# A sixteen-head attention chain on eight cores: mask row in the key stack, paired weighing, and score bursts ahead of later projections

**Profile.** One profiled execution on the slowest core, in us unless ns is written; L12 is line 12 of the kernel. 1 busy time (PEld: TensorE's weight loads), 2 busy tenths in 40 slices (PEclk: granted clock), 3 DMA queues, 4 the chain that ended last, 5 costly groups with the idle time before them and its releaser, 6 DMA issues.

```text
span 213.1 us, 3607 instructions; the slowest of 8 cores (210.0 to 213.1 us)
## 1 busy us (share of the span) xinstructions
PE 187.1 (88%) x1258; PEld 146.1 (69%) x1258; DVE 115.4 (54%) x342; ACT 103.5 (49%) x293; POOL 30.2 (14%) x44
## 2 busy tenths in 40 slices
PE   6697999998969999999977999869698997799883
PEld 2596855555769979998965889756366744587852
DVE  3155976664440137948995667643993249833021
ACT  0363887761457245373161464513858129924710
POOL 4224000071000000346683000000000200000000
PEclk9999999999999999999999999988859999999999
DMA  4934599999910047000000000000000000000000
GB/s 98 241 109 111 144 205 288 294 305 349 353 53 3 0 138 255 5 3 2 0 0 0 3 0 0 3 0 0 2 0 3 0 0 3 2 0 3 0 0 25
DMA packets 5488, 15.98 MB, mean 75 GB/s; under 512 B 960, under 2 KB 3264, under 8 KB 4704
## 3 DMA queue, kind: packets, MB, share of 16 engines
q1 hardware_dynamic: 5472, 15.76, 24.9%
HBM read 15.04 MB, written 0.72 MB: 74 GB/s over the span
## 4 chain that ended last, share of the span: by engine, by line
PE 65%; DVE 13%; ACT 7%; DMA 6%; issue 5%; SPq 1%; POOL 1%; DVEq 0%; POOLq 0%; ACTq 0%
PE bank L705 26%; PE bank L868 10%; PE bank L848 6%; ACT AREA L1135 4%; PE bank L712 3%; DMA W<-wts 3%; PE bank L827 2%; PE bank L839 2%; PE bank L673 2%; PE bank L920 2%; PE bank L966 2%; DMA KST<-split_dram 2%; DVE SP L1487 2%; PE bank L803 2%; DVE bank L1480 1%
## 5 line engine op out<-in xcount | busy, mean ns | idle before, releaser
L1135 ACT ACTIVATE AREA<-AREA,NM 128x256 f32<-128x256 f32 x64 | 31.8, 500 | 12.4 <-DVE NM L1388 12.3
L705 PE MATMUL bank<-AREA,W 128*128 128x128 f32 x288 | 35.0, 278 | 1.3 <-ACT AREA L1146 0.7
L705 PEld LDWEIGHTS bank<-AREA,W 128*128 128x128 f32 x288 | 33.2, 192 | 2.8 <-DVE AREA L1412 1.0
L848 PE MATMUL bank<-CON,AREA 128*128 128x128 f32 x128 | 21.1, 291 | 5.4 <-ACT AREA L1135 5.4
L868 PE MATMUL bank<-AREA,VP 128*32 128x128 f32 (+1 forms) x192 | 25.2, 324 | 0.7 <-DVE AREA L1397 0.7
L848 PEld LDWEIGHTS bank<-CON,AREA 128*128 128x128 f32 x128 | 15.0, 148 | 12.4 <-issue 12.2
L705 PE MATMUL bank<-Y,W 128*128 128x128 f32 (+1 forms) x120 | 17.6, 301 | 2.4 <-DVE Y L1353 2.0
L705 PEld LDWEIGHTS bank<-Y,W 128*128 128x128 f32 x120 | 15.3, 196 | 4.1 <-DVE Y L1353 2.8
L868 PEld LDWEIGHTS bank<-AREA,VP 128*32 128x32 f32 x192 | 12.4, 114 | 8.1 <-issue 4.6
L1098 ACT ACTIVATE Y<-AREA 128x256 f32<-128x256 f32 x12 | 5.0, 416 | 24.0 <-DVE AREA L1335 24.0
L1388 DVE CUSTOM_DVE_ANT_0 AREA<-bank,C 128x256 f32<-128x256 f32 x32 | 12.2, 421 | 8.0 <-PE bank L839 7.8
(11 more groups left out here) (178 smaller groups left out, 296.0 us busy)
## 6 DMA issues: line engine op xcount, KB each, us to landing
W<-wts SPq DMA_DIRECT2D x2, 2048.0 KB, 12.6
W<-wts SPq DMA_DIRECT2D x2, 768.0 KB, 15.5
W<-wts SPq DMA_DIRECT2D x1, 1536.0 KB, 28.6
W<-wts SPq DMA_DIRECT2D x1, 1280.0 KB, 21.8
W<-wts SPq DMA_DIRECT2D x1, 1152.0 KB, 18.2
W<-wts SPq DMA_DIRECT2D x1, 1024.0 KB, 25.4
W<-wts SPq DMA_DIRECT2D x3, 256.0 KB, 6.5
SP<-con SPq DMA_DIRECT2D x1, 512.0 KB, 15.5
```

What stands on the lines that cost most here:

```text
L705: last = pe.matmul(ps[:, mt * n:(mt + 1) * n], wt(name, kt, m0 + mt * P, m0 + (mt + 1) * P), rhs(kt), start=(kt == 0), stop=(kt == kts - 1))
L848: last = pe.transpose(ps[:, kt * S + i * R:kt * S + (i + 1) * R], PR[:, (BEFORE[k] + v) % HEADS, i, kt * P:(kt + 1) * P], ident)
L1135: last = act.activation(PR[:, n % HEADS, i, :], TS[:, n % HEADS, i, :], ACT.Exp, scale=-1.0, bias=NM[:, k, u, i:i + 1], accum_out=SUM[:, k ...
```

**Old kernel.**

| what | value |
|---|---|
| time, median of 3 runs | 216.84 us (213.79 to 229.15) |
| the profiled execution | 215.18 us |
| span of its slowest core | 213.1 us |
| PE busy | 187.1 us (88%) |
| PEld busy | 146.1 us (69%) |
| DVE busy | 115.4 us (54%) |
| ACT busy | 103.5 us (49%) |
| POOL busy | 30.2 us (14%) |

**Task.**

```python
B, S, D, NH, HD = 4, 256, 256, 16, 16
# attention 1: keys and values from the context, one mask bit for each key
q, k, v = layer_norm(x) @ q_w + q_b, ctx @ k_w + k_b, ctx @ v_w + v_b
scores = einsum('bhqd,bhkd->bhqk', q, k) / sqrt(HD)
scores = where(mask[:, None, None, :], scores, finfo(float32).min)
x = x + einsum('bhqk,bhkd->bhqd', softmax(scores), v) @ cproj_w + cproj_b
x = x + mlp(layer_norm(x))
x = rwkv_block(x, ctx)
# attention 2 (keys and values from the normed x) and 3 (from the context)
scores = scores * mask - 10000.0 * (1.0 - mask)
x = x + einsum('bhqk,bhkd->bhqd', softmax(scores), v) @ w_o + b_o
...
x = x + mlp(layer_norm(x))
x = x + alpha * adapter(x, ctx)
```

**Change tried.** In attention 1 the mask of the keys becomes a 97th row of the key stack, bf16, against a row of ones in the query stack, so that the score matmuls add it; VectorE then takes the minimum straight from PSUM in one instruction for both halves, and ScalarE takes the exponential from PSUM. The mask is loaded ahead of the first weights and made on VectorE right after the first key split. The weighing of attention 1 is done for two units at a time. One in four of its transposed units is copied by ScalarE, where it was one in three. The selection columns of the query stack lie next to each other, 128 for a head and part, where they were 96 read with a stride.

Ahead of attention 2 the picking of the core's own rows comes first, then one key and one query projection and a burst of four score units; the second key and query projections, the values and a bias fold come within unit 0 and 2. The last four score units of attentions 2 and 3 come two and two, after units 3 and 5. Attention 3's second query projection comes after its first burst. ScalarE copies five of eight transposed units there, where it was seven.

```diff
--- before.py
+++ after.py
@@ -120,6 +120,9 @@
 CEARLY, CKEPT = CPLACE["headsum"], CPLACE["spread"]
 
 
+ONE_PAIR = float(np.frombuffer(np.uint32(0x3F803F80).tobytes(), np.float32)[0])
+
+
 def constants(half):
     c = np.zeros((P, CTOT), np.float32)
     p = np.arange(P)
@@ -215,7 +218,7 @@
 
     own = [OWN]
 
-    out = [("table", LOG_EXP), ("warm", 7)] + each(("center", 0)) + [("k", 0, 0), ("k_split", 0, 0)] + each(("rstd", 0))
+    out = [("table", LOG_EXP), ("warm", 7)] + each(("center", 0)) + [("k", 0, 0), ("k_split", 0, 0), ("key_mask",)] + each(("rstd", 0))
     out += [("k", 0, 1), ("k_split", 0, 1), ("fold_bias", 0), ("bias_put", 0)] + split("q", 0) + [("v", 0), ("masks",), ("q_stack", 0, 0), ("v_put", 0)]
     out += attend(0, between={0: [("q_stack", 0, 1)], 1: [("q_stack", 0, 2)], 3: [("q_stack", 0, 3)]})
     out += norm(1, table=GELU, filler=[("k", 2, 0)])
@@ -230,10 +233,10 @@
         out += [("scan", m)] + during.get(m, [])
     out += each(("wkv",)) + each(("hcenter",)) + [("warm", 2)] + each(("hrstd",)) + [("fold_k3",)] + each(("rwkv_out",))
     out += norm(3, table=SIGMOID, filler=[("warm", 3), ("fold_bias", 4), ("warm", 2)]) + each(("shift2",), ("ffn",)) + [("bias_put", 4)] + [("table", LOG_EXP)] + each(("ffn_out",))
-    out += norm(4, filler=[("v3",), ("fold_bias", 5)]) + [("k", 1, 0), ("pick", 0), ("bias_put", 5), ("q", 1, 0), ("k", 1, 1), ("q", 1, 1)]
-    out += attend(1, own, {0: [("v", 1)], 1: [("v_put", 1)], 7: [("pick", 1)]})
-    out += [("residual_bias",)] + norm(5, own) + [("q", 2, 0), ("q", 2, 1)]
-    out += attend(2, own, {0: [("warm", 4)], 1: [("warm", 3)]})
+    out += norm(4, filler=[("v3",)]) + [("pick", 0), ("k", 1, 0), ("q", 1, 0), ("burst", 1, 0, 4)]
+    out += attend(1, own, {0: [("k", 1, 1), ("q", 1, 1), ("v", 1)], 2: [("fold_bias", 5), ("v_put", 1)], 3: [("burst", 1, 4, 2), ("bias_put", 5)], 5: [("burst", 1, 6, 2)], 7: [("pick", 1)]})
+    out += [("residual_bias",)] + norm(5, own) + [("q", 2, 0), ("burst", 2, 0, 4)]
+    out += attend(2, own, {0: [("q", 2, 1), ("warm", 4)], 1: [("warm", 3)], 2: [("warm", 2)], 3: [("burst", 2, 4, 2)], 5: [("burst", 2, 6, 2)]})
     out += norm(6, own, table=GELU, filler=[("fold_v3",)]) + mlp(1, own)
     return out + [("warm", 3), ("adapt_scores",), ("warm", 4), ("adapt_turn",), ("warm", 3), ("adapt_out",)]
@@ -243,10 +246,12 @@
     kind, *a = stage
     if kind == "att":
         k, u = a
-        scores = [("scores", k, u)] * (u < units(k)) if k == 0 else [("scores", k, u + g) for g in range(BURST) if u % BURST == 0 and u < units(k)]
-        return scores + [("probsT", k, u - TURN_LAG[k])] * (0 <= u - TURN_LAG[k] < units(k))
+        return [("scores", k, u)] * (k == 0 and u < units(k)) + [("probsT", k, u - TURN_LAG[k])] * (0 <= u - TURN_LAG[k] < units(k))
     if kind == "busy":
         return [("busy", a[1])]
+    if kind == "burst":
+        k, u, count = a
+        return [("scores", k, u + g) for g in range(count)]
     if kind == "fold_bias":
         return [("bias", a[0])]
     if kind == "lowrank":
@@ -300,7 +305,7 @@
 
 def turned_by_scalar(k, u):
 
-    return u % 8 != 7 if k else u % 3 == 1
+    return u < 5 if k else u % 4 == 1
 
 
 def stacked_by_scalar(k, j):
...
@@ -422,7 +427,7 @@
         WMEAN_OF = whole(15, 2).rearrange("p (k t n) -> p k t n", k=2, t=DT)
         IDLE = sb("IDLE", P, dt=BF16)
 
-        SELECT = sb("SELECT", PARTS, sum(RUNS), P, dt=BF16)
+        SELECT = sb("SELECT", PARTS, HPT, P, dt=BF16)
         psum = [ctx.enter_context(nc.psum_tensor(f"bank{b}", [P, 512], F32)) for b in range(8)]
         long_bank = psum[LONG]
...
@@ -490,6 +499,10 @@
 
         BEFORE = [sum(units(i) for i in range(k)) for k in range(ATTS + 1)]
 
+        def probs_done(n):
+
+            return emptied(("scores", 0, n)) if n < BEFORE[1] else (probs_ready, n - BEFORE[1] + 1)
+
         def wt(name, kt, m0, m1):
             _, at, _, n = WPLACE[name]
             return W[:, at + kt * n + m0:at + kt * n + m1]
@@ -616,12 +629,13 @@
                 if s == 0:
                     sp.dma_start(CON[:, 0:CEARLY], con[:, 0:CEARLY]).then_inc(const_loaded, 16)
             sp.dma_start(C[:, :, :], cT).then_inc(context_loaded, 16)
+            sp.dma_start(M0U[:, :], mask0).then_inc(key_mask_loaded, 16)
             load_chunk(0)
             sp.dma_start(VEC[:, :], vec).then_inc(vectors_loaded, 16)
             for c in range(1, FIRST_CHUNKS):
                 load_chunk(c)
             sp.dma_start(VB[:, :, :], vb).then_inc(bias_loaded, 16)
-            for buf, src in ((M0U[:, :], mask0), (M1[:, :], mask1), (M2[:, :], mask2), (STATE[:, :, :], state)):
+            for buf, src in ((M1[:, :], mask1), (M2[:, :], mask2), (STATE[:, :, :], state)):
                 sp.dma_start(buf, src).then_inc(masks_loaded, 16)
 
             def save(which, k, tile):
@@ -646,6 +660,10 @@
                 if kind in ("k_split", "q_split") and not by_tensor(kind[0], *a):
                     which = "kq".index(kind[0])
                     save(which, *a)
+                    if stage == ("k_split", 0, 0):
+
+                        sp.wait_ge(key_mask_ready, 1)
+                        sp.dma_start(KST[0][SROWS:SROWS + 1, :, :], CM[0:1, :].unsqueeze(1).to_broadcast([1, NH, S])).then_inc(key_mask_stored, 16)
                     stack(which, *a)
                 if stage == ("q_split", 0, DT - 1):
                     for c in range(FIRST_CHUNKS, len(CHUNK)):
@@ -799,8 +817,7 @@
                 ps = open_bank(key)
                 for i, h in enumerate(group(name, k, j)):
                     for c in range(PARTS):
-                        pick_rows = SELECT[:, c].rearrange("p g (r h) -> p g r h", h=HPT)[:, :, :, h % HPT]
-                        last = pe.matmul(ps[0:SROWS, i * n:(i + 1) * n], pick_rows, (KP, QP)[which][:, 0, c, 0:n],
+                        last = pe.matmul(ps[:, i * n:(i + 1) * n], SELECT[:, c, h % HPT], (KP, QP)[which][:, 0, c, 0:n],
                                          start=(c == 0), stop=(c == PARTS - 1))
                 close_bank(key, last)
@@ -826,23 +843,28 @@
                 ps = open_bank(("scores", k, u))
                 close_bank(("scores", k, u), pe.matmul(ps[:, :], QF[rows, t, 0:R], KBY[k][rows, t].rearrange("p e n -> p (e n)"), start=True, stop=True))
 
+            def burst(k, u, count):
+                for g in range(count):
+                    score_pair(k, u + g)
+
             def att(k, u):
-                if k and u < units(k) and u % BURST == 0:
-                    for g in range(BURST):
-                        score_pair(k, u + g)
                 if k == 0 and u < units(k):
+                    rows = SROWS + 1
+                    if u == 0:
+                        pe.wait_ge(key_mask_stored, 16)
+                        pe.wait_ge(ones_ready, 1)
                     for i, (h, rt) in enumerate(items(k, u)):
                         pe.wait_ge(*head_stacked("k", k, h))
                         pe.wait_ge(*head_stacked("q", k, h))
                         if i == 0:
                             ps = open_bank(("scores", k, u))
-                        last = pe.matmul(ps[:, halves[i]], QST[0:SROWS, h, rt * R:(rt + 1) * R], key_stack[k][0:SROWS, h, :],
+                        last = pe.matmul(ps[:, halves[i]], QST[0:rows, h, rt * R:(rt + 1) * R], key_stack[k][0:rows, h, :],
                                          start=True, stop=True)
                     close_bank(("scores", k, u), last)
                 if 0 <= u - TURN_LAG[k] < units(k):
                     v = u - TURN_LAG[k]
                     ps = open_bank(("probsT", k, v))
-                    pe.wait_ge(probs_ready, BEFORE[k] + v + 1)
+                    pe.wait_ge(*probs_done(BEFORE[k] + v))
                     for kt in range(ST):
                         for i in range(2):
                             last = pe.transpose(ps[:, kt * S + i * R:kt * S + (i + 1) * R],
@@ -852,12 +874,12 @@
             def weigh(k, u):
 
                 v = u - TURN_LAG[k] - 1
-                if v < 0 or k and v % 2 == 0:
+                if v < 0 or v % 2 == 0:
                     return
-                if v == (1 if k else 0):
+                if v == 1:
                     pe.wait_ge(*emptied(("v", k)))
 
-                both = (v - 1, v) if k else (v,)
+                both = (v - 1, v)
                 for w in both:
                     pe.wait_ge(*emptied(("probsT", k, w)))
                 products = [(w, HEAD_ORDER[w], slice(0, S)) for w in both] if k == 0 else [(w, 2 * w + i, slice(i * R, (i + 1) * R)) for i in range(2) for w in both]
...
@@ -1127,14 +1149,12 @@
                     if u >= HEADS:
 
                         act.wait_ge(*filled(("probsT", k, u - HEADS)))
-                    if k:
-                        act.wait_ge(scores_min, n - BEFORE[1] + 1)
-                    else:
-                        act.wait_ge(*emptied(("scores", k, u)))
+                    act.wait_ge(scores_min, n + 1)
```

(46 more changed lines are left out.)

**After the run.** The edit saved 4.2% of the run time.

The changed kernel takes 206.56 us (median of 4 runs, 206.5 to 221.73) beside 217.5 us before (median of 4 runs, 213.79 to 229.15); the ratio is 0.958, 95% interval 0.952 to 0.964. The profiled execution took 206.5 us. Its slowest core has a span of 204.4 us, where it was 213.1. In some executions a few cores have a mean granted clock of only 0.80 to 0.87 and take some 15 us longer (the 221.73 us here, all eleven executions of the last two experiments, and one of seven of the kernel before in their series), and there only the other cores are read.

The account below looks back on a forecast made before the run. The prediction took TensorE to bound attention 1. Gains of 5.5 us there, 4 us at attention 2 and 1.5 us in attention 3 summed to 11 us, from about 215.5 to 204.5 us; it expected 205 us, range 200 to 210.

Parts of the forecast that it names:

- attention 1 is bound by TensorE: Attention 1's steady part: TensorE busy for all 18.3 us, VectorE and ScalarE for 12.9 and 13.2.
- a pair of weighings costs 1.1 us and not 2.0: Attention 1: pairing weighings that write different row blocks makes a pair cost about 1.1 us, as attention 2 already showed.
- a unit at 1.3 us: Attention 1: a unit falls from 1.75 to about 1.3 us, so sixteen units give 5 to 7 us.
- 5.5 net: Attention 1: 5 to 7 us from units, up to 1 from packed columns, about 0.7 cost; 5.5 us taken.
- the packed selection columns save up to 1 us: Selection columns of attention 1's query stack: packing them gives up to 1 us.
- the mask load costs 0.7 ahead: Mask load ahead of the first weights and mask work ahead of the norm: together a cost of about 0.7 us.
- the scores of attention 2 start about 4 us earlier: Ahead of attention 2: the pick first and one query projection ahead start the scores about 4 us earlier.
- these 4 us are kept: Attention 2: moved projections fill time; VectorE and ScalarE become the limit at about 1.5 us a unit, keeping 4 us.
- attention 3 gains 1.5 us: Attention 3: one projection less ahead and smaller bursts give 1.5 us.
- waits, not work: Attention 3: TensorE has 13.7 us in 17.0, the others 12.5 and 12.3, so waits make its length.
- The sum of 11 us: Whole kernel: attention 1, the earlier scores of attention 2 and attention 3 together gain 11 us, from about 215.5 to 204.5.

Follow-up runs that it names:

- the last two experiments: Changed kernel with attentions 2 and 3's later burst as one of four, or with seven of eight copies on ScalarE: 220.99 and 222.36 us beside 217.38 before.

**Why the prediction was right, and where it missed.**

The main causes of the measured gain, 217.5 to 206.56 us, are two. The first is weighing two units at a time in attention 1: with that edit alone in the kernel before, attention 1 fell from 31.5 to 27.5 us and the kernel took 212.58 us beside 216.7. The second is the order ahead of attention 2, the pick first and two of the four projections behind the first score burst: alone it cut the way from attention 1's last weighing to attention 2's first scores from 93.9 us (mean of the cores) to 89.1 on seven of eight cores, and the kernel took 209.86 us beside 216.7. Attention 1's part of the change alone took 212.0 us; the ratios of that part and of the order, 0.978 and 0.973, multiply to 0.951 (an estimate), where the whole change measured 0.958.

- The prediction said that attention 1 is bound by TensorE, and that a pair of weighings costs 1.1 us and not 2.0. That was right: eight records took 1.06 us. It put a unit at 1.3 us; measured was 1.39 on the slowest core, as TensorE now waits for copies and exponentials (12.0 us busy of 14.0). The length fell by 5.35 us on most cores. The sum took 5.5 net, and on the slowest core it was 4.5 less 0.3 for a later start. That core took 26.93 us where most took 26.13: its TensorE stood still for 0.64 us before unit 8, the first unit whose queries come by DMA. By the DMA rows the last piece of that stack, issued near 27.7 us, took 3.9 us, which fits the scores' start at 31.69; this was read, not tried.
- It said that the packed selection columns save up to 1 us, and that the mask load costs 0.7 ahead. The six selection weight loads took 0.56 to 0.71 us where they took 1.13, but all but the first of these groups lie beside other work, and the mask row, selection and copies together are worth 1.4 us. The Trainium skill, "TensorE: Matmul & The Clock Gate", Weight-path perf modes — Fast Weight Load (FWL) and DoubleRow, says of fast weight load that it "is on when the number of weights is 128 and the input dtype is not FP32". The loads went from 96 to 128 bf16 columns and became shorter, which agrees, but the stride went too, so no run here tells the two apart. The cost of 0.7 us does not stand out: the first scores came at 20.0 to 21.1 us, 20.4 in the mean of the cores, where they had come at 19.6 to 21.0, 20.2 in the mean.
- It said that the scores of attention 2 start about 4 us earlier. At equal clock that was near: the order is worth 3.6 us. On the slowest cores it was 5.1 us, and the other 1.5 us are a term that the sum left out. Before, TensorE's granted clock fell to 0.50 for 3.4 us from 142.4 on, late in its wait for the picked rows, and the three projections took 3.4 us up to the scores, where they need 1.9 at full clock; with the new order the clock stays at 1.00 there.
- It said that these 4 us are kept, with VectorE and ScalarE as the limit inside attention 2. This missed. On cores at full clock attention 2 itself grew from 17.54 to 18.82 us: 0.4 us by the new order, as the later projections delay its first transposes, and 0.9 by the split later burst and the moved copies. The slowest cores hide this, 20.27 us before and 20.33 after, because the clock fell inside attention 2 on both, for 6.8 us before and for 3.4 after.
- It said that attention 3 gains 1.5 us by one projection less ahead and smaller bursts. This step failed: attention 3 lost 0.6 us, 16.95 to 17.53. The distance from attention 2's last weighing to attention 3's first scores is 6.60 us with one or with two query projections ahead: the first scores wait for ScalarE's work on the first projection, and the second ran in that shadow. With attention 3 put back whole, its length was 16.95 us again and the kernel took 205.61 us. Splitting the later burst makes VectorE wait 0.31 us for unit 6's scores; giving three copies to VectorE makes the third weighing wait for the first of them. Undoing the first gives back 0.40 us of attention 3, undoing the second 0.28.
- It read attention 3 as "waits, not work", from 13.7 us of TensorE in 17.0. The waits were there, but they were for VectorE and ScalarE, which between the first and the last unit had no room: of the 8 us from 178 to 186 of the kernel before they were busy for 7.46 and 7.95.

```profile
178.00:186.00 8.00, 6.29 (x62) 4.24 (x63) 7.46 (x29) 7.95 (x28) 0.00 (x0) 1.00 0.01 3
```

- The sum of 11 us stood against 8.7 us in spans: 1.3 us too much in attention 1, 1.1 too little ahead of attention 2 and 2.1 too much in attention 3. The time, 206.56 us against 205, lies in the range; that the terms missed by only 2.3 us in all is in part luck, as 1.5 us of the gain ahead of attention 2 came from the clock, which stood nowhere in the sum.

**What to carry to other kernels.**

Where small matmuls write different row blocks of the same bank, issue two such groups right behind each other, with no full-width matmul between them, and read from a stage that already does so what a pair costs. A projection that the first consumer doesn't need goes behind it, but it pays only if TensorE, and not the engine that copies its result, ends the wait: look at what ended the wait ahead of the first scores. Compare lengths on cores at the same granted clock, or a fall of the clock passes for a cost or hides one. Before moving copies from one engine to another, look at which consumer waits for each of them: here it was a copy in the middle of the tail, and not the two in a row at its end, that made attention 3 longer.

**What the runs showed of the hardware.**

Two weighings into different 32-row blocks took no longer than one: eight records in 1.06 us, four in 1.05, both with the records alternating and, in the last two units of attention 1 of the kernel before, one weighing after the other. VectorE's minimum over 512 elements from PSUM took 0.69 us, as much as a copy of 512 (0.68), where the two additions with minimum over 256 took 0.42 each. With the old order the granted clock fell to 0.50 shortly ahead of attention 2's first scores on all 24 traced cores of three kernels, and with the new order on none of 24. On some cores of the changed kernel it still fell inside attention 2, with a mean of 0.66 from 145 to 150 us on the slowest, and the attention took 20.3 us and not 18.8. That granted clock, TensorE being busy all of the time:

```profile
145.00:150.00 5.00, 5.00 (x32) 3.04 (x30) 2.98 (x11) 3.80 (x14) 0.00 (x0) 0.66 0.00 0
```
